# A graph layer's first stage with four consecutive nodes on a partition, group 0 loaded from there, a shorter last group, and two x groups moved

### What does this kernel compute?

```python
h = jnp.maximum(_layernorm(x, axis=-1), 0.0)
rel_inputs = jnp.concatenate([h[src], h[dst], edge_attr_128], axis=-1)
rel_effects = relu(rel_inputs @ re_w1 + re_b1) @ re_w2 + re_b2          # hidden 256
agg_effects = jax.ops.segment_sum(rel_effects, dst, num_segments=12500)
out = x + relu(concatenate([h, agg_effects], -1) @ ea_w1 + ea_b1) @ ea_w2 + ea_b2
```

### What was edited?

- Node `q * 512 + 4 * p + t` is now in partition `p`, tile `t` of quad `q` (before: `q * 512 + 128 * t + p`), so that a partition's four rows of x (2 KB) and of P (4 KB) lie in one piece of HBM. The transposes write, and the products with `w1a` read, columns of stride 4.
- `local` is made on ScalarE instead of VectorE, and so are the two copies into `local_row`, now in the order of the destination.
- The loads of group 0 are issued after quad 19's store, ahead of the stores of quads 20 to 24; the statistics of x group 0 are taken between quads 14 and 20. TensorE waits for the last copies of P after group 0's first transposes.
- The last group has 10 tiles instead of 14 (before, 704 of its edges were repeats of the group ahead and masked).
- The x groups are 0, 18, 42, 62 and 86. The last group's window is loaded ahead of the sums of the end tiles.

```diff
-    NXC = -(-NQ // 2)
+    NXC = N // (2 * QUAD * L)
+    LASTQ = N // (QUAD * L)
+    ROWS = (N - LASTQ * QUAD * L) // QUAD
...
-    NU = NG * PAIRS
+    REAL = E - (NG - 1) * GE
+    TL = 2 * (-(-REAL // (2 * L)))
+    GL = TL * L
+    NU = (NG - 1) * PAIRS + TL // 2
...
-    X_GROUPS = (0, 18, 42, 66, 90)
+    X_GROUPS = (0, 18, 42, 62, 86)
...
+    DECIDED = 20
...
-        spread = of_stage1[:, 2 * QUAD * D:2 * QUAD * D + GE]
+        spread = of_stage1[:, 0:GE]
-        h_quad = of_stage1[:, 0:2 * QUAD * D].rearrange("p (b t d) -> p b t d", b=2, t=QUAD)
+        h_quad = of_stage1[:, GE:GE + 2 * QUAD * D].rearrange("p (b t d) -> p b t d", b=2, t=QUAD)
...
-        P_rows = P_dram.rearrange("(q t p) c -> q p t c", t=QUAD, p=L)
+        P_rows = P_dram.rearrange("(q p t) c -> q p (t c)", t=QUAD, p=L)
-        x_rows = x[0:FULL * L, :].rearrange("(t p) d -> p t d", p=L)
+        x_rows = x[0:LASTQ * QUAD * L, :].rearrange("(q p t) d -> p q (t d)", t=QUAD, p=L)
...
-        GROUP_LOOPS = [(4, 16), (20, 40), (44, 64), (68, 88), (92, 108)]
+        GROUP_LOOPS = [(4, 16), (20, 40), (44, 60), (64, 84), (88, 108)]
...
-                for q in range(NQ):
+                for q in range(DECIDED):
                     if q % 2 == 0 and 4 + q // 2 < NXC:
                         load_x(4 + q // 2)
...
                     store_P(Step(q))
...
                 def windowed():
-                    sp.wait_ge(s.local_st, 32)
+                    sp.wait_ge(s.begins_in, 32)
+                    sp.wait_ge(s.hT_ok, 2)
+                    load_hTw(Step(0), window(Step(0)))
+                    sp.wait_ge(s.local_st, 48)
+                    load_row(Step(0))
+                    load_col(Step(0))
+                    sp.wait_ge(s.range_ok, 1)
+                    load_features(Step(0))
+                    sp.wait_ge(s.zeroed, 1)
+                    for q in range(DECIDED, NQ):
+                        store_P(Step(q))
+                        if q < DECIDED + 4:
+                            zero_tile(Step(q - DECIDED))
                     sp.wait_ge(s.hT_ok, NQ)
-                    sp.wait_ge(s.zeroed, 1)
-                    sp.wait_ge(s.begins_in, 32)
-                    for t in range(4):
-                        zero_tile(Step(t))
...
                         if stored.turn is None and stored.k == NG - 2:
-                            sp.wait_ge(s.win_st, 16 * (NG - 1))
+                            load_window(g.back(1), node_after, [g.back(-1)])
                             for i in range(2):
                                 sp.dma_start(end_S[:, i, :], sums_dram[end_node[i]:end_node[i] + L, :]).then_inc(s.end_S_in, 16)
-                        load_window(g.back(1), node_after, [g.back(-1)])
+                        else:
+                            load_window(g.back(1), node_after, [g.back(-1)])
...
-                        for u in range(PAIRS):
+                        for u in range(TL // 2 if g.turn is None and g.k == NG - 1 else PAIRS):
...
+                    if q == 2:
+                        act.wait_ge(s.less_ok, 1)
+                        nc.scalar.activation(local[0:NG, :], recv[0:NG, :], ACT.Identity, bias=less_first[0:NG, 0:1]).then_inc(s.local_ok, 1)
...
+                    if q in (5, 7):
+                        half = (q - 5) // 2
+                        act.wait_ge(s.tail_masked, 1)
+                        tiles = slice(half * TG // 2 * L, (half + 1) * TG // 2 * L)
+                        nc.scalar.copy(local_row[0:NG, tiles].rearrange("g (t p) -> g t p", p=L),
+                                       local[0:NG, :].rearrange("g (p t) -> g t p", t=TG)[:, half * TG // 2:(half + 1) * TG // 2, :]
+                                       ).then_inc(s.row_ok, 1)
+                    if q == 9:
+                        act.wait_ge(s.tail_masked, 1)
+                        nc.scalar.copy(last_row[q0:NG, :].rearrange("g (t p) -> g t p", p=L),
+                                       local[q0:NG, GE - GL:GE].rearrange("g (p t) -> g t p", t=TL)).then_inc(s.row_ok, 1)
...
-                    nc.vector.tensor_scalar(local[0:NG, :], recv[0:NG, :], first[0:NG, 0:1], None, ALU.subtract).then_inc(s.local_ok, 1)
+                    nc.vector.tensor_scalar(less_first[0:NG, :], first[0:NG, :], -1.0, None, ALU.mult).then_inc(s.less_ok, 1)
...
-                stage0 = {3: count_locals, 5: take_most, 6: find_faults,
-                          8: lambda: turn_rows(0), 10: lambda: turn_rows(1), 13: split_w1c, 20: take_flag}
+                stage0 = {1: count_locals, 6: take_most, 7: find_faults, 13: split_w1c, 16: take_flag}
...
+                    if 14 <= q < 14 + PAIRS:
+                        take_x_stats(0, (2 * (q - 14), 2 * (q - 14) + 1))
...
-                        mm = nc.tensor.transpose(hT_bank[q % 2][:, t * L:(t + 1) * L], h_quad[:, q % 2, t, :], ident[:, :])
+                        mm = nc.tensor.transpose(hT_bank[q % 2][:, :].rearrange("d (p t) -> d t p", t=QUAD)[:, t, :], h_quad[:, q % 2, t, :], ident[:, :])
...
-                                                  hT_all[:, n * L:(n + 1) * L], w1a[:, :], start=True, stop=True)
+                                                  of_quad[:, 2 * half + t, :], w1a[:, :], start=True, stop=True)
...
-                pe.wait_ge(s.P_ok, 2 * NQ)
...
                     transpose_features(Step(0))
-                    run(pe, NU + 2, edge_step, UNROLL, EDGE_LOOPS)
+                    pe.wait_ge(s.P_ok, 2 * NQ)
+                    run(pe, NG * PAIRS + 2, edge_step, UNROLL, EDGE_LOOPS)
```

More of the change, by code:

```diff
@@ L45, in bass_gnn_preln_layer_kernel @@
     RING = 8
-    NXC = -(-NQ // 2)
+    NXC = N // (2 * QUAD * L)
+    LASTQ = N // (QUAD * L)
+    ROWS = (N - LASTQ * QUAD * L) // QUAD
+    assert NQ == LASTQ + 1 == 2 * NXC + 1 and LASTQ * QUAD * L + ROWS * QUAD == N
     TG = 14
@@ L183, in bass_gnn_preln_layer_kernel @@
         first = early(1)
+        less_first = early(1)
         lead = early(1)
@@ L199, in bass_gnn_preln_layer_kernel @@
         of_stage1 = e_in[:, :, :, :].rearrange("p b t d -> p (b t d)")
-        spread = of_stage1[:, 2 * QUAD * D:2 * QUAD * D + GE]
+        spread = of_stage1[:, 0:GE]
         recv = spread.bitcast(i32)
-        h_quad = of_stage1[:, 0:2 * QUAD * D].rearrange("p (b t d) -> p b t d", b=2, t=QUAD)
+        h_quad = of_stage1[:, GE:GE + 2 * QUAD * D].rearrange("p (b t d) -> p b t d", b=2, t=QUAD)
         row = sb("row", [L, 2, GE], bf16)
+        last_row = row[:, 1, 0:GL]
         col = sb("col", [L, 2, TG])
@@ L251, in bass_gnn_preln_layer_kernel @@
         o_out = sb("o_out", [L, 2, D])
-        names = """c2_in w1a_in b1_in weights_in ident0 consts zeroed dst_in first_ok lead_ok local_ok spread_ok range_ok outside_ok
+        names = """c2_in w1a_in b1_in weights_in ident0 consts zeroed dst_in first_ok less_ok lead_ok local_ok spread_ok range_ok outside_ok
             faults_ok flag_ps flag_ok tail_masked tail_cols row_ok local_st x_pad x_fill x_rest_in x_in0 x_in1 x_in2 x_in3 x_tile0 x_tile1 xs_ok xa_ok xd_ok xr_ok xn_ok hsT_ok iota_again whi_ok wlo_ok picks bias_hi bias_lo fills begins_in
@@ L293, in bass_gnn_preln_layer_kernel @@
         flag_bank = eT_bank[1][:, 0:1]
-        P_rows = P_dram.rearrange("(q t p) c -> q p t c", t=QUAD, p=L)
+        P_rows = P_dram.rearrange("(q p t) c -> q p (t c)", t=QUAD, p=L)
         Q_rows = Q_dram.rearrange("(q t p) c -> q p t c", t=QUAD, p=L)
-        x_rows = x[0:FULL * L, :].rearrange("(t p) d -> p t d", p=L)
+        x_rows = x[0:LASTQ * QUAD * L, :].rearrange("(q p t) d -> p q (t d)", t=QUAD, p=L)
+        x_quads = x_ring[:, :, :].rearrange("p (q t) d -> p q (t d)", t=QUAD)
         class Step:
@@ L385, in load_x @@
                 def load_x(c):
-                    t0, t1 = 2 * c * QUAD, min(2 * (c + 1) * QUAD, FULL)
-                    at = t0 % (RING * QUAD)
                     if c >= 4:
                         sp.wait_ge(s.h_ok, 2 * (c - 3))
-                    sp.dma_start(x_ring[:, at:at + t1 - t0, :], x_rows[:, t0:t1, :]).then_inc(x_sem[c % 4], 16)
+                    sp.dma_start(x_quads[:, 2 * c % RING:2 * c % RING + 2, :], x_rows[:, 2 * c:2 * c + 2, :]).then_inc(x_sem[c % 4], 16)
                 for c in range(2):
@@ L404, in load_x_rest @@
                     sp.wait_ge(s.x_pad, 1)
-                    sp.dma_start(x_ring[0:REST, FULL % (RING * QUAD), :], x[FULL * L:N, :]).then_inc(s.x_rest_in, 16)
+                    sp.dma_start(x_quads[0:ROWS, LASTQ % RING, :],
+                                 x[LASTQ * QUAD * L:N, :].rearrange("(p t) d -> p (t d)", t=QUAD)).then_inc(s.x_rest_in, 16)
                 for tile, source in ((w1b[:, :], re_w1[D:2 * D, :]), (w1c[:, :], re_w1[2 * D:3 * D, :]),
@@ L418, in store_P @@
                     sp.wait_ge(s.P_ok, 2 * (q.i + 1))
-                    sp.dma_start(P_rows[bass.ds(q.i, 1)].rearrange("o p t c -> (o p) t c"),
-                                 P_out[:, q.k % 4, :, :]).then_inc(P_st[q.k % 4], 16)
```

(84 more changed lines are left out.)

### What did one profiled run look like?

One profiled execution on the slowest core, in us unless ns is written; L12 is line 12 of the kernel. 1 busy time (PEld: TensorE's weight loads), 2 busy tenths in 40 slices (PEclk: granted clock), 3 DMA queues, 4 the chain that ended last, 5 costly groups with the idle time before them and its releaser, 6 DMA issues.

```text
span 1987.4 us, 58480 instructions
## 1 busy us (share of the span) xinstructions
PE 1911.9 (96%) x15358; PEld 1852.2 (93%) x15358; DVE 1756.0 (88%) x4096; ACT 1521.5 (77%) x3781; POOL 1489.3 (75%) x1588
## 2 busy tenths in 40 slices
PE   5689998899999999999999999999999999999999
PEld 4589998899999999999999999999999999999999
DVE  8669988879998989789999997999999989999988
ACT  5568876678887877778888877888888768888776
POOL 7777777777777777777777777777777777777775
PEclk9999999999999999999999999999999999999999
DMA  9977776667777777777777777777777767777775
GB/s 280 289 234 225 229 229 201 213 206 239 237 236 228 233 234 229 217 228 238 234 234 233 233 233 223 235 233 233 233 235 235 233 202 236 239 234 239 238 232 152
DMA packets 274683, 458.38 MB, mean 231 GB/s; under 512 B 74741, under 2 KB 196514, under 8 KB 274578
## 3 DMA queue, kind: packets, MB, share of 16 engines
q1 hardware_dynamic: 199562, 255.95, 41.1%
q0 software_dynamic: 74144, 201.03, 34.7%
q10 hardware_dynamic: 872, 0.17, 0.1%
HBM read 398.94 MB, written 50.70 MB: 226 GB/s over the span
## 4 chain that ended last, share of the span: by engine, by line
PE 69%; DMA 10%; DVE 8%; issue 5%; POOL 4%; SPq 2%; ACT 1%; DVEq 0%; POOLq 0%; ACTq 0%
PE bank L1299 8%; PE bank L1332 7%; PE bank L1302 7%; PE bank L1300 7%; PE bank L1303 7%; PE bank L1301 7%; PE bank L1333 7%; PE bank L1276 6%; DMA e_in<-in_edge_attr 6%; POOL area L669 4%; PE bank L1231 2%; PE bank L1260 2%; PE bank L1264 2%; PE bank L1259 2%; PE bank L1247 2%
## 5 line engine op out<-in xcount | busy, mean ns | idle before, releaser
L669 POOL DMA_INDIRECT area<-P_dram,idx x1498 | 1417.4, 946 | 458.4 <-issue 403.5
L822 ACT ACTIVATE hhi<-bank 128x512 fp32r<-128x512 f32 x784 | 473.4, 604 | 292.3 <-DVE bank L1056 180.8
L1056 DVE TENSOR_TENSOR bank<-bank,area 128x512 f32<-128x512 f32 x749 | 518.5, 692 | 34.7 <-DMA area<-P_dram,idx 16.8
L1087 DVE SCALAR_TENSOR_TENSOR hlo<-bank,hhi 128x512 fp32r<-128x512 f32 x784 | 537.6, 686 | 11.2 <-ACT hhi L822 0.9
L1299 PE MATMUL bank<-whi,ehi 128*128 128x256 f32 x1568 | 512.2, 327 | 8.6 <-DVE hlo L1087 8.5
L1067 DVE TENSOR_TENSOR elo<-bank,ehi 128x256 fp32r<-128x256 f32 x784 | 329.5, 420 | 145.1 <-ACT ehi L816 127.6
L1332 PE MATMUL bank<-hhi,oh 128*128 128x258 f32 x1568 | 450.2, 308 | 0.3 <-DVE hlo L1087 0.3
L1302 PE MATMUL bank<-Qhi,ohT 128*128 128x256 f32 x1568 | 443.1, 283 | 0.0
L1303 PE MATMUL bank<-Qlo,ohT 128*128 128x256 f32 x1568 | 442.7, 282 | 0.0
L1300 PE MATMUL bank<-wlo,ehi 128*128 128x256 f32 x1568 | 442.4, 282 | 0.0
L1301 PE MATMUL bank<-whi,elo 128*128 128x256 f32 x1568 | 442.2, 282 | 0.0
(11 more groups left out here) (127 smaller groups left out, 2425.6 us busy)
## 6 DMA issues: line engine op xcount, KB each, us to landing
e_in<-in_edge_attr SPq DMA_DIRECT2D x112, 896.0 KB
row<-local_row_dram SPq DMA_DIRECT2D x112, 448.0 KB, 5.1
area<-P_dram,idx POOLq DMA_INDIRECT x1498
sums_dram<-zeros SPq DMA_DIRECT2D x116, 129.0 KB
win<-sums_dram SPq DMA_DIRECT2D x112, 129.0 KB
sums_dram<-win_out SPq DMA_DIRECT2D x111, 129.0 KB
P_dram<-area SPq DMA_DIRECT2D x25, 512.0 KB, 5.0
S_in<-sums_dram SPq DMA_DIRECT2D x95, 129.0 KB
```

The source lines that it names most:

```text
L669: nc.gpsimd.indirect_dma_start(out=P_in[:, b, t, :], out_offset=None, in_=P_dram[:, :], in_offset=bass.IndirectOffsetOnAxis(ap=idx[:, g.k ...
L822: nc.scalar.activation(hhi[:, v.k % 2, :, 0:HID], pre[v.k % 2], ACT.Relu).then_inc(s.hi_ok, 1)
L1056: nc.vector.tensor_tensor(pre[b], pre[b], P_in[:, g.k % 2, 2 * at:2 * at + 2, :], ALU.add).then_inc(s.pre_ok, 1)
L1087: nc.vector.scalar_tensor_tensor(hlo[:, b, :, 0:HID], pre[b], 0.0, hhi[:, b, :, 0:HID].bitcast(f32), ALU.max, ALU.subtract).then_inc(s.lo_ ...
```

### What were the times without the change?

| | before |
|---|---|
| median of 3 runs | 1994.39 us (1990.78 to 1996.6) |
| the profiled execution's own time | 1989.2 us |
| its span | 1987.4 us |
| PE (matmul) busy | 1911.9 us, 96% |
| DVE busy | 1756.0 us, 88% |
| ACT busy | 1521.5 us, 77% |
| POOL busy | 1489.3 us, 75%, 1588 instructions |
| DMA | 458.38 MB, mean 231 GB/s |
| chain that ended last | PE 69%, DMA 10%, DVE 8%, issue 5%, POOL 4% |

### What was expected?

GpSimd's row of gathers was taken to set the end: 5.0 us for four gathers, about 1 of slack, 1.5 from an earlier start, less 1 for the tail, made 6.5 us; predicted 1988 us, range 1981 to 1995.

### Faster or slower?

New time over old: 1.0016, so close to no change.

The changed kernel took 1996.49 us (median of 12 runs, 1994.22 to 2000.76) beside 1994.09 us before (12 runs): ratio 1.0016, 95% interval 1.0008 to 1.0023, or 3.2 us slower. The profiled execution took 1995.6 us, with a span of 1993.8 us. Single executions of one kernel differ from their median by up to 5 us, and the profiled one of the kernel before (1989.2 us) was faster than all its timed runs, so the spans' difference of 6.4 us overstates the loss.

The account below looks back on a forecast made before the run.

Parts of the forecast that it names:

- GpSimd's row of gathers: Main stage: 1498 gathers of P, 1.252 us each, 1875.8 us in all, set the end; TensorE beside it with almost no slack.
- Group 0's earlier start: Start of main stage: loading group 0 early gains little, since it only waits for group 1's gathers, after the 70 of x.
- the first gather would start 0 to 3 us earlier: End of first stage: gathers beside wide VectorE operations took 1.42 instead of 0.94; moving these gains 0 to 3 us.
- 1.5 in the sum: First stage: the earlier start of the gathers, entered in the sum as a gain of 1.5 us.
- The way to the slower side: Group 0's loads ahead of the last five P stores hold the first gather beyond 100 us; slower had chance 0.06.
- the short last group bares the store and load of the last windows: Kernel's end: window round trip bared by the short last group; with the held-back first gather, about 1999 us.
- The main stage's terms: Main stage and end: 5.0 us from fewer gathers, about 1 of slack behind them, less 1 for the tail.
- 5.0 us for four gathers: Main stage, GpSimd: the ten-tile last group removes 4 gathers, 5.0 us.
- 1 of slack: End of main stage: about 1 us of slack now behind the gathers, counted as a gain.
- less 1 for the tail: Kernel's end: 1 us lost, as the tail has less time to store and reload the last windows.
- the moved x groups: Late main stage: last x group from 90 to 86, gather limit 70.1 us earlier, 62.0 us more TensorE behind: 8 less.

Follow-up runs that it names:

- The main stage's part alone, with 112 rows stored: Kernel before plus x groups 62 and 86, ten-tile last group, last window loaded ahead of end tiles' sums; all 112 `local_row` rows stored at once: 1993.82 us, ratio 0.9990.

### Why was the prediction wrong?

The main cause of the measured outcome: the gathers of P, which pace the main stage, started 7.1 us later (102.13 us instead of 95.02), because the last stores of P landed late. Two parts of the change did that, each shown alone. Issuing group 0's loads ahead of the last five stores of P costs 5.0 us: with these stores first and all else as changed, the ratio to the kernel before was 0.9991 instead of 1.0016. Storing `local_row`, the groups' receivers in rows of 3584 bytes, in 111 rows and a single one instead of 112 costs 4.0 us: with all 112 rows stored at once, and the ten-tile group's row in a tensor of its own, the ratio was 0.9996. (The split came with the ten-tile last group; its lines are not among those shown of the diff.) With both undone the first gather started at 93.26 us and the ratio was 0.9971 (0.9960 to 0.9983). The intervals are some 2 us on either side of each ratio, and some 3 us of each difference between two.

- That GpSimd's row of gathers paces the kernel: right. With both causes undone the first gather came 8.9 us sooner than in the changed kernel (102.13 to 93.26), and the time fell by 9.0 us. Group 0's earlier start (8.3 us) was gone by group 12, as forecast.
- That the first gather would start 0 to 3 us earlier, 1.5 in the sum: this is the step that failed. The 70 gathers of x did end 3.6 us earlier than P's first gather had begun, but GpSimd then waited 10.72 us for a store of P. I took the stores' landing for granted, since the kernel before showed no wait there; yet its last store landed only 2.0 us before the last gather of x ended, so a first gather 1.5 us earlier already needed it about as early as it came. With both causes undone the first gather came 1.8 us earlier than before, inside the 0 to 3, and still waited 1.92 us for a store.
- The way to the slower side was named in half: group 0's loads ahead of the last five stores, first gather beyond 100 us. It happened (102.13), and I gave all slower cases a chance of 0.06. It needed no more than to see that the last quad's copy waits for the buffer of the store right behind 1.3 MB of loads. The other condition put beside it, that the short last group bares the store and load of the last windows, came true as well (2.4 us, below). The time put on both, 1999 us, was close to the measured 1996.49, in part by luck, since the 111 rows had no place in it.
- The other half, the store in 111 rows, I passed over as a detail of the shorter last group. In the traces its rows were 2.5 in flight and took 8.4 us, against 6.3 and 3.6 us for the 112 of the kernel before. The late x load in the chain behind it landed after 12.1 to 14.4 us in the four kernels with 111 rows, after 10.50 us in the kernel before, and after 7.6 to 8.4 us in the three other kernels with 112.
- The main stage's terms (5.0 us for four gathers, 1 of slack, less 1 for the tail: 5 us) were too large. The main stage's part alone, with 112 rows stored, gained 2.0 us (ratio 0.9990, interval 0.9981 to 1.0000). Two mis-sized terms show in the traces. The row of gathers, from the first one's start to the last one's end, became 2.3 us shorter and not 5.0; in the seven kernels with four gathers fewer it is from 3.0 us shorter to 2.0 us longer, one trace of each, and where the rest went is not shown. And the tail grew by 2.4 us (13.1 instead of 10.7 from the last pair to the end), since the store of a window and the load of the end tiles' sums, 2.38 and 2.19 us in the chain, are now on the chain that ended last. Whether the moved x groups gained anything was not tried apart and stays open.
- The sum without the two causes was near: 1994.09 x 0.9971 = 1988.3 us, against 1988 predicted. That is luck in part, since two terms were off in opposite directions: the main stage gained 2.0 us instead of 5, and the first stage 3.8 (0.9990 to 0.9971, with an interval of some 3 us) instead of 1.5. The first gather moved by 2.0 us between these two kernels (95.29 to 93.26).

### What carries over to other kernels?

Where one engine's row of transfers paces a kernel, look for what its first one waits, and keep everything that is not needed before it behind that in the queue: a load that starts one group earlier is worth nothing if the gathers of the next group start later. Splitting one row off a transfer can change how many DMA engines share it: look at how many of its packets are in flight before and after, and at the landing times of the transfers behind it. And a wait that the profile of before does not show is no proof of room: look how long before its use a transfer landed (2.0 us here), when the change puts new traffic in front of it.

### What did the runs show of the hardware that was not expected?

- Longer rows of x and P came with no clear change of the DMA rate. From 0 to 104 us the packets fell from 33060 to 14238, with 29.98 and 30.14 MB moved, and the mean rate was 288 GB/s before and 290 after, stalls included. With both causes of the stalls undone it was 309 in that window; from 20 to 88 us it was 315, against 309 in the kernel before. No run tried the row length of both alone.
- Weight loads with a stride of 4 fp32 took 327 ns, against 190 contiguous in the kernel with the products and stores of P in the old order, both for 128x128 from 77 to 82 us at a granted clock of 1.00.
- A stall in the first stage was followed by a lower clock. The busy time and the granted clock of stretches of the changed kernel (busy us and count of PE, PEld, DVE, ACT, POOL, then PEclk, DMA share, GB/s):

```profile
58.00:62.00 4.00, 4.00 (x22) 3.72 (x21) 3.35 (x19) 1.86 (x4) 3.09 (x4) 1.00 0.99 333
62.00:66.00 4.00, 2.16 (x10) 1.86 (x8) 0.00 (x0) 0.67 (x2) 3.09 (x4) 1.00 0.99 344
66.00:70.00 4.00, 0.00 (x0) 0.00 (x0) 2.65 (x16) 2.21 (x6) 3.08 (x4) 0.73 0.79 286
70.00:74.00 4.00, 3.58 (x11) 3.07 (x12) 3.93 (x23) 1.33 (x3) 3.01 (x4) 0.50 0.65 227
74.00:78.00 4.00, 4.00 (x21) 3.69 (x20) 3.89 (x26) 2.55 (x7) 2.86 (x4) 0.92 0.53 193
```

TensorE idled from 66 to 70 us, behind the late x load, and the granted clock then stood at 0.50, that is 1.2 of 2.4 GHz, from 70 to 74 us: 11 matmuls in that stretch, 21 in the next at 0.92. With both causes undone every such stretch from 46 to 86 us stood at 1.00. What this cost in time was not tried apart.
